# Sharing the integer products of a quantised gated FFN between VectorE and GpSimd, with the up step computed first

## The edit

The maximum of the up values is sent to GpSimd before the last gated maxima, and the up step is computed before the gated step. ScalarE makes three halves of up integers (now kept in place in `big_u`) as soon as the up step is there, and then the rest in a fixed order. The second half of every quarter is made as int32, and its product is an int32 product: GpSimd makes it for three quarters, VectorE for the last. The rounding of the product is done in two halves, since one half is f32 and the other int32. The key block of layer 1 moves on VectorE behind the first four residuals.

```diff
-MX, MG, MZ, MU, MP = 1, 2, 3, 4, 5
+MX, MG, MU, MZ, MP = 1, 2, 3, 4, 5
...
-        nz = part(TMP, 0, [P, 2, HF], I16)
-        nu = part(TMP, HF, [P, 2, HF], I16)
+        nz = [part(TMP, 0, [P, 2, HF], I16), part(TMP, HF, [P, 2, HF], I32)]
+        NU = [BIGU[:, :].bitcast(I16).rearrange("p (j n) -> p j n", j=FJ)[:, 0:3, :],
+              BIGU[:, :].bitcast(I32).rearrange("p (j n) -> p j n", j=FJ)[:, 3:6, :]]
+        PR = [GT[:, 0:3, :], BIGG[:, :].bitcast(I32).rearrange("p (j n) -> p j n", j=FJ)[:, 3:6, :]]
...
+        INTS = [(0, 0), (1, 0), (0, 1), (2, 0), (1, 1), (3, 0), (2, 1), (3, 1)]
+
+        def gated_int(q, h):
+            return nz[h][:, q % 2, :].rearrange("p (j n) -> p j n", j=3)
+
+        def up_int(q, h):
+            o = q * QB if h else 2 * q * QB
+            return NU[h][:, :, o:o + QB]
+
+        def product(eng, q, h):
+            return eng.tensor_tensor(PR[h][:, :, q * QB:(q + 1) * QB], gated_int(q, h), up_int(q, h), ALU.mult)
...
             all_max(MG)
+            all_max(MU)
             all_max(MZ)
-            all_max(MU)
+            for q in range(NQB - 1):
+                pool.wait_ge(s.nzu_done, INTS.index((q, 1)) + 1)
+                pool.wait_ge(s.p_done, q + 2)
+                product(pool, q, 1).then_inc(s.pp_done, 1)
             all_max(MP)
...
+            def up_ints(q, h):
+                act.activation(up_int(q, h), UT_[:, 3 * h:3 * h + 3, q * QB:(q + 1) * QB], ACT.Copy, scale=sc[:, 17:18])
+
+            def gated_ints(q, h):
+                if q >= 2:
+                    act.wait_ge(s.pp_done if h else s.p_done, q - 1)
+                act.activation(gated_int(q, h), GT[:, 3 * h:3 * h + 3, q * QB:(q + 1) * QB], ACT.Copy,
+                               scale=sc[:, 22:23] if h else sc[:, 15:16]).then_inc(s.nzu_done, 1)
+
+            act.wait_ge(s.scal_u, 1)
+            for q, h in INTS[0:3]:
+                up_ints(q, h)
             act.wait_ge(s.scal_z, 1)
-            with act.Fori(0, NQB) as q:
...
+            for n, (q, h) in enumerate(INTS):
+                if n >= 3:
+                    up_ints(q, h)
+                gated_ints(q, h)
...
+            q = NQB - 1
+            mark0 = rounded(q)
+            largest_up(q, 0)
+            gated0(q, mark0)
+            largest_up(q, 1)
             dve.wait_ge(s.um_ps, 2)
-            dve.wait_ge(s.dve_step, c.base)
+            dve.wait_ge(s.dve_step, c.base + c.n)
+            dve.tensor_reduce(sc[:, 4:5], amU[:, :], AX.X, ALU.max).then_inc(s.am_sb, 1)
+            gated1(q)
+            dve.wait_ge(s.ar_sb, MU)
+            step_of(16, sc[:, 5:6], sc[:, 10:11])
+            dve.sem_inc(s.scal_u, 1)
+            largest_gated(q, 0)
+            largest_gated(q, 1)
...
-            with dve.Fori(0, NQB) as q:
...
+            first_half(0)
+            first_half(1)
+            largest_product(0, 0, s.p_done, 1)
+            largest_product(1, 0, s.p_done, 2)
+            for q in range(2, NQB):
+                first_half(q)
+                largest_product(q - 2, 1, s.pp_done, q - 1)
+                largest_product(q, 0, s.p_done, q + 1)
+            dve.wait_ge(s.nzu_done, INTS.index((NQB - 1, 1)) + 1)
+            product(dve, NQB - 1, 1).then_inc(s.p_done, 1)
+            largest_product(NQB - 2, 1, s.pp_done, NQB - 1)
+            largest_product(NQB - 1, 1, s.p_done, NQB + 1)
...
             def product_steps(o, n):
-                b = GT[:, :, ds(o, n)]
-                dve.tensor_scalar(b, b, sc[:, 20:21], MAGIC, ALU.mult, ALU.add).then_inc(s.tq_p, 1)
+                for h in range(2):
+                    ins = dve.tensor_scalar(GT[:, half(h), ds(o, n)], PR[h][:, :, ds(o, n)], sc[:, 20:21], MAGIC,
+                                            ALU.mult, ALU.add)
+                ins.then_inc(s.tq_p, 1)
...
+            for u in range(4):
+                x2(u, pb[u])
+            key_block()
+            stats([rows(u) for u in range(4)], s.mv_c, (s.x2_done, 4))
+            y3_made(0)
+            with dve.Fori(1, NT // 4 - 1) as i:
+                c.enter(i - 1, 4)
```

## What the kernel has to compute

```python
def act_qdq(x):
    qmax = 2.0 ** (ACT_BITS - 1) - 1.0          # ACT_BITS = 16
    scale = jnp.maximum(jnp.max(jnp.abs(x)) / qmax, 1e-12)
    return jnp.clip(jnp.round(x / scale), -qmax - 1.0, qmax) * scale
...
x = act_qdq(x)
up = act_qdq(x @ lpbq_dequant(w_up).T)
gate = act_qdq(x @ lpbq_dequant(w_gate).T)
sig = fixed_qdq_u16(jax.nn.sigmoid(gate))
gate = act_qdq(gate * sig)
o = act_qdq(gate * up)
return o @ lpbq_dequant(w_down).T
...
x = x + jnp.tanh(g_xattn[0]) * _L0_xattn_ref(_layernorm(x, axis=-1), ...)
x = x + jnp.tanh(g_ffn[0]) * _L0_ffn_ref(_layernorm(x, axis=-1), ...)
x = x + jnp.tanh(g_xattn[1]) * _L1_xattn_ref(_layernorm(x, axis=-1), ...)
x = x + jnp.tanh(g_ffn[1]) * _L1_ffn_ref(_layernorm(x, axis=-1), ...)
```

## Baseline

| what | us |
|---|---|
| median of the timed runs | 523.18 |
| time of the profiled execution | 522.82 |
| its span in the profile | 520.7 |
| busy: TensorE / VectorE / ScalarE / GpSimd | 426.7 / 337.8 / 257.1 / 115.8 |
| last maximum of the gated values ends | 167.40 |
| ScalarE's first pass of the product stage starts | 169.85 |
| VectorE's last reduction of the product's maxima starts | 201.05 |
| first matmul of the down projection starts | 204.12 |

### One profiled run, no edit

The page is one execution under the profiler, slowest core; times in us unless marked ns, Lnnn a source line. Parts: engine busy times, 40 slices in busy tenths (PEclk is TensorE's granted clock), DMA queues, the critical chain, the costliest instruction groups (busy, mean ns, idle before and its releaser), DMA issues.

```text
span 520.7 us, 7273 instructions
## 1 busy us (share of the span) xinstructions
PE 426.7 (82%) x2132; PEld 289.1 (56%) x2133; DVE 337.8 (65%) x739; ACT 257.1 (49%) x446; POOL 115.8 (22%) x135
## 2 busy tenths in 40 slices
PE   3795669999998004999999999999883599999992
PEld 3585534444445003888766766667562356776771
DVE  1759796346999799754666687666866345545451
ACT  2353345558995994402375566565662243342310
POOL 4333123300000000410094000100011535443132
PEclk9978669999998555999999999999996599999998
DMA  7800000000001004000298000000007212121000
GB/s 236 232 2 1 1 1 2 0 0 0 0 0 55 0 0 97 1 1 0 91 390 327 1 1 0 2 0 2 0 28 218 69 54 65 59 62 44 17 28 0
DMA packets 27386, 27.16 MB, mean 52 GB/s; under 512 B 11579, under 2 KB 23554, under 8 KB 27107
## 3 DMA queue, kind: packets, MB, share of 16 engines
q1 hardware_dynamic: 25155, 21.73, 13.0%
q0 software_dynamic: 2208, 5.14, 3.3%
HBM read 22.63 MB, written 5.15 MB: 53 GB/s over the span
## 4 chain that ended last, share of the span: by engine, by line
PE 65%; DVE 9%; ACT 6%; issue 5%; POOL 1%; DMA 0%; DVEq 0%; ACTq 0%; POOLq 0%
PE bank L1507 54%; PE bank L1747 5%; PE bank L1554 2%; ACT big_u L727 2%; PE bank L1941 2%; PE bank L1765 1%; ACT tmp L839 1%; DVE big_g L1227 1%; DVE mx L1322 1%; ACT tmp L835 1%; DVE big_g L1323 1%; DVE amP L1231 1%; PE bank L1773 1%; DMA big_u<-token_rows,k_blockdiag 0%; DVE tmp L1438 0%
## 5 line engine op out<-in xcount | busy, mean ns | idle before, releaser
L1507 PE MATMUL bank<-yT,ffn_w 128*128 x192 | 85.0, 605 | 4.0 <-ACT yT L727 2.8
L727 ACT ACTIVATE big_u<-bank 77x512 f32<-77x512 f32 (+3 forms) x102 | 56.3, 581 | 26.8 <-PE bank L1747 24.3
L1507 PEld LDWEIGHTS bank<-yT,ffn_w 128*128 128x128 f32 x192 | 37.1, 194 | 50.7 <-issue 48.6
L1507 PE MATMUL bank<-ffn_w,big_u 128*128 128x256 f32 x192 | 44.9, 394 | 6.9 <-ACT big_u L727 6.9
L1507 PEld LDWEIGHTS bank<-ffn_w,big_u 128*128 128x128 f32 x192 | 37.8, 199 | 12.5 <-ACT big_u L727 7.0
L1507 PE MATMUL bank<-big_g,yT 128*128 x92 | 43.9, 621 | 0.7 <-issue 0.7
L727 ACT ACTIVATE yT<-bank 128x256 f32<-128x256 f32 (+1 forms) x51 | 21.3, 466 | 45.7 <-PE bank L1554 26.8
L1507 PE MATMUL bank<-big_u,yT 128*128 x184 | 41.8, 380 | 1.6 <-DVE yT L1470 1.6
L974 ACT ACTIVATE yT<-yT 128x512 f32<-128x512 f32 x23 | 14.5, 630 | 56.3 <-DVE yT L1466 53.8
L1507 PE MATMUL bank<-k_blockdiag,big_g 128*128 128x308 f32 x128 | 40.1, 429 | 2.4 <-DVE big_g L1323 2.2
L898 ACT ACTIVATE big_g<-big_g 128x308 f32<-128x308 f32 x64 | 29.0, 456 | 26.0 <-DVE big_g L1323 25.5
(11 more groups left out here) (267 smaller groups left out, 803.1 us busy)
## 6 DMA issues: line engine op xcount, KB each, us to landing
big_g<-in_L_ffn_W SPq DMA_DIRECT2D x1, 4096.0 KB, 13.4
big_u<-in_L_ffn_W SPq DMA_DIRECT2D x1, 4096.0 KB, 25.0
x_rows<-in_x SPq DMA_DIRECT2D x2, 1024.0 KB, 7.0
ffn_w<-in_L_ffn_b SPq DMA_DIRECT2D x1, 2048.0 KB, 25.9
tmp<-bias_by_distance SPq DMA_DIRECT2D x2, 616.0 KB, 5.6
token_rows<-x_rows SPq DMA_DIRECT2D x1, 1032.0 KB, 7.4
tmp<-in_L_ffn_b SPq DMA_DIRECT2D x1, 1024.0 KB, 5.2
token_rows<-x_rows SPq DMA_DIRECT2D x1, 774.0 KB, 9.2
```

Of the source, the lines that this page charges most:

```text
L727: act.activation(out_, in_, ACT.Copy, **k).then_inc(done, 1)
L1507: return pe.matmul(out_, lhsT=lhsT, rhs=rhs, start=first, stop=last)
```

## Forecast, written ahead of the run

The prediction took VectorE to set the pace in the product stage, with ScalarE close behind. It summed -5.6 + 0.3 + 1.6 = -3.7 us to 519.5 us, range 517.3 to 522.2.

## Timing with the edit

New time over old: 0.9953, so close to no change.

The changed kernel took 521.18 us (median of 13 runs, 519.63 to 522.15), the kernel before 523.44 us in the same rounds. The ratio is 0.9953, with a 95% interval of 0.9939 to 0.9967: about 2.3 us faster, where 3.7 us were forecast. The profiled execution took 520.62 us.

What follows compares the result with a forecast made beforehand.

Steps and rivals of the forecast that it cites:

- the sum: Whole kernel: 5.6 us gained in the product stage, 0.3 and 1.6 us lost after it, -3.7 us in all.
- The stage's end: Product stage: it ends near 195.4 us, 5.6 us earlier than before.
- Thirteen ScalarE passes: Product stage: from about 171.1 us, at about 1.46 us each with starts overlapping a little, they end near 190.2 us.
- VectorE's first ten: Product stage: VectorE's ten earlier passes fit beside ScalarE's thirteen, which end near 190.2 us.
- The integer product: Product stage: GpSimd takes 3 to 4 us for each, against 2.78 us for a 128x1536 multiply.
- The gated integers: Product stage: ScalarE begins them at about 171.1 us, 1.25 us later, as the up step comes first.
- GpSimd's products stay hidden: Product stage: GpSimd's three integer products, at 3 to 4 us each, end in time and add nothing to the stage.
- The last product: Product stage: GpSimd's last integer product may start at 187.4 us and has until about 192 us.
- VectorE's passes beside GpSimd: Product stage: ten fit beside ScalarE's, then a product and two maxima take 5.2 us; no slowdown was counted.
- What is given back: After the product stage: two losses, 0.3 us at the first down tile and 1.6 us of stall at the transposes.
- The first rounding: Start of the down projection: rounding in halves delays the first down tile by about 0.3 us.
- The stall at the first LayerNorm transposes: After the down projection: LayerNorm factors queue behind GpSimd's key products ending near 221.3 us; TensorE loses 1.6 us.

## Review

### Why the range held, and the sum did not

**The main cause of the gain.** The kernel became 2.3 us faster (ratio 0.9953) because GpSimd made three of eight products that VectorE had made. With all else as changed, but all eight products on VectorE, the kernel took 523.66 us, the ratio 0.9994, and TensorE started the down projection at 203.06 instead of 200.31 us. The rest of the change nets to nothing: without GpSimd's help the last reduction still moved up by 1.65 us, and the rounding in halves (0.26 us there) and TensorE's wait at the first transposes (1.43 us there) ate that.

**The stage's end was forecast well.** Thirteen ScalarE passes were said to set the pace, with VectorE's first ten fitting beside them, and the stage to end 5.6 us earlier. VectorE's last reduction started 5.4 us earlier (196.02 against 201.05 us, and this execution came 0.33 us late into the stage). ScalarE's passes ran without a break from 171.29 to 190.46 us, 19.2 us where 19.1 us were forecast, and VectorE was done with its ten at 190.40 us. The integer product, taken at 3 to 4 us, measured 3.44 us. The gated integers, said to start 1.25 us later, started 1.1 us later (171.29 against 169.85 us, less 0.33 us).

**The step that failed: that GpSimd's products stay hidden, so that its maximum follows the last reduction as before.** The last product was given until about 192 us and ended at 191.05 us, in time for VectorE. But the sum had no term for what comes behind it, and that cost 0.94 us: the maximum started 1.20 us after the reduction started, in the kernel before 0.26 us after. GpSimd changes its code between a product and an all-reduce, the instruction that takes its maximum. The change (`MODIFY_POOL_CONFIG` in the trace) began at 191.3 us, behind its last product, and the all-reduce started 5.9 us later, at 197.22 us, though its operand was there at 196.18 us. By these numbers the product would have had to end by about 190 us (an estimate: 196.18 us less 5.9 us, and 0.25 us ahead of the change). With two products on GpSimd the change began at 185.7 us and the maximum came 0.30 us after the reduction; with none there was no change of code between and it came after 0.25 us. In the four other executions with three products it came after 0.88 to 1.30 us, 5.6 to 6.1 us behind the start of the change. The Trainium skill (GPSIMD Engine Reference, 2.1 Instruction dispatch) states about 6 us, measured as 5.95 us, for loading a kernel's code behind such a configuration instruction, with nothing visible in the profile meanwhile. This case's trace agrees: 5.6 to 6.1 us ahead of the all-reduce, and 6.7 us on the way back to ordinary instructions in the run with the LayerNorm factors moved ahead of the key products.

The change back, behind the maximum of the gated values, most likely held GpSimd's first product as well. It began at 170.1 us, and the product started at 176.83 us, 0.42 us after its operand was there (the second product started 0.15 us after its own). In the run with two GpSimd products that lag was 1.26 us.

**VectorE's passes beside GpSimd were taken at full speed.** Three of its five products took 2.23, 1.95 and 2.17 instead of 1.75 us, 1.1 us in all. Each ended 1.61 us after GpSimd's product that was running when it began, so it did hardly any of its work until then. The eight products without GpSimd's took 1.747 to 1.757 us. Of the 1.1 us only the last 0.42 us lengthened the stage: the first two delays, 0.68 us, were used up beside ScalarE's passes, with VectorE done at 190.40 us and the last product able to start at 190.46 us. That the stage's end held with these delays left out was partly luck. The Trainium skill (SBUF — State Buffer, Who interferes with whom) says that a VectorE instruction with two inputs in SBUF contends with a GpSimd instruction that reads SBUF, and that the order of issue decides which of the two blocks. The trace agrees: the three that began beside a GpSimd product were the ones held. VectorE's maxima, with one input, kept 1.74 us.

**What is given back was sized well.** The first rounding was charged 0.3 us and took 0.28 us (2.81 to 3.09 us from GpSimd's maximum to TensorE's start). The stall at the first LayerNorm transposes was charged 1.6 us and took 1.44 us: 0.90 us of wait, and 1.41 instead of 0.87 us in the chain of waits. The cause was as said, the LayerNorm factors queueing behind the key products on GpSimd. With the factors ahead of them, and GpSimd's code changed early, TensorE had no wait there, and the kernel took 520.25 us; with VectorE's key block back ahead of the residuals it had none either, and the kernel took 520.77 us.

**The sum.** -5.36 + 0.94 + 0.28 + 1.44 = -2.70 us stands against the forecast -5.6 + 0.3 + 1.6 = -3.7 us. TensorE's first 96 matmul records of the down projection were 0.33 us longer than before (23.67 against 23.34 us), and the next stretch, to 249.32 us, was 0.22 us longer, which gives -2.15 us there. The 0.33 us is TensorE's clock. TensorE had been idle for most of the product stage, and its granted clock, read in stretches of 1 us, was 0.50 (1.2 GHz) from the first matmul at 200.31 to about 205.8 us and then 1.00 (2.4 GHz); in the kernel before it was 0.50 from 204.12 to about 208.9 us. In kernels with the same order there, the records took from 22.99 us (4.1 us of them at half clock) to 24.02 us (6.2 us), so the 0.33 us are not charged to the change. That the time stayed in the forecast range, with 2.3 us gained where the sum had 3.7 us, is owed to the width of the range.

### What to carry to other kernels

Before GpSimd takes work between two of its all-reduces, look for the change of its code. In these runs it began when the last instruction of the other kind ended, and the next instruction came 5.6 to 6.1 us later ahead of an all-reduce, and 6.7 us or more on the way back; it is free only where that much idleness lies between. Look in the trace for where it stands: behind a wait followed by a bare semaphore increment it began only when the wait was over. A tiny instruction of the next kind, put where GpSimd is idle, paid it early on the way back to ordinary instructions; ahead of an all-reduce this was not tried. And count VectorE's two-input instructions beside GpSimd's as standing still while that one runs; let its reductions run beside them instead.

### What was not expected of the hardware

- The change of GpSimd's code holds whatever comes next, also when GpSimd has been idle for long. With the LayerNorm factors moved ahead of the key products, 22.7 us of idleness (197.6 to 220.3 us) went unused because the change stood behind a wait, and the kernel was 3.4 us slower than the kernel before (526.98 against 523.61 us).
- The holding up goes both ways. GpSimd's maximum of the up values, 0.35 us beside a VectorE reduction, took 1.78 us beside a VectorE product of two tensors, and ended 0.21 us after it (164.84 against 164.63 us).
